# A selective scan and a ternary feed-forward layer on eight cores: places for the lead stage's diagonals, two weight sums moved to ScalarE, and a new order of what stands between the lead stage's steps

### What is the reference?

```python
def selective_scan_layer(x):                       # x (4, 1024, 512), D_STATE = 16
    x_dbl = einsum('bld,ed->ble', x, W_xproj)
    dlt, Bm, Cm = x_dbl[..., :64], x_dbl[..., 64:80], x_dbl[..., 80:]
    delta = softplus(einsum('blr,dr->bld', dlt, W_dt) + b_dt)
    A = -exp(A_log)
    h = exp(delta * A) * h + delta * Bm * x        # over time, for each channel and state
    return einsum('bdn,bn->bd', h, Cm) + x * D_param

def bitlinear(x, w):                               # w ternary: sign(round(w / mean|w|)) * mean|w|
    return einsum('bsd,od->bso', absmax_quant(layer_norm(x)), ternarize_weights(w))

x = x + selective_scan_layer(layernorm(x))
x = x + bitlinear(gelu(bitlinear(layernorm(x), w_fc)), w_proj)
```

### What was edited?

The lead diagonals get a place each, in the memory of `bs`, and are built at the steps of `DIAG_AT`. Two of the three sums of magnitudes that VectorE made (pieces 1 and 3) go to ScalarE. The skip product (u times D) is cut into sixteen pieces that stand behind own runs 12 to 27; the first gather starts the accumulation in its place. The weights' mean is made at step 12 instead of 40 and 49, and projections, softplus, roundings and signs get new step numbers. TensorE's filler transposes ahead of the stage go from 52 to 68.

```diff
-    WARM_UP, WARM_DELTA, WARM_FFN = 30, 52, 26
+    WARM_UP, WARM_DELTA, WARM_FFN = 30, 68, 26
-    POOL_STEPS = [4, 6, 9, 11, 14, 16, 19, 21, 25, 29, 33, 37, 41, 46, 51, 57]
+    POOL_STEPS = [4, 6, 8, 10, 11, 13, 16, 19, 22, 26, 35, 38, 44, 48, 50, 57]
-    ABS_BY_DVE = (0, 1, 3)
+    ABS_BY_DVE = (0,)
     AT = dict(
-        pe_ut0=3, pe_ut1=4, pe_ut2=4, pe_ut3=7, pe_dc0=9, pe_dc1=10, pe_dc2=10, pe_dc3=12, pe_bt=14, pe_z0=17, pe_z1=19,
-        pe_z2=20, pe_z3=21, pe_gamma=40, pe_dut0=52, pe_dut1=53,
-        dve_r0=23, dve_z0=29, dve_r1=30, dve_z1=38, dve_gamma=49,
-        act_lead_dut0=0, act_lead_dut1=0, act_lead_dut2=3, act_lead_dut3=4, act_ut0=8, act_ut1=9, act_dc=14, act_bt=16,
-        act_z0=22, act_e0=24, act_z1=28, act_e1=29, act_ln=39, act_dut0=58, act_dut1=60,
-        abs1=0, abs3=7, round0=55, round1=56, round2=58, round3=61, sign1=56, sign0=62, sign2=62, sign3=62,
-        corr0=31, corr1=35, du0=44, du1=51, ln0=39, ln1=45,
+        pe_ut0=7, pe_ut1=8, pe_ut2=8, pe_ut3=8, pe_dc0=9, pe_dc1=10, pe_dc2=10, pe_dc3=13, pe_bt=17, pe_z0=19,
+        pe_z1=20, pe_z2=25, pe_z3=27, pe_gamma=12, pe_dut0=53, pe_dut1=55, dve_r0=27, dve_z0=33, dve_r1=30, dve_z1=35,
+        dve_gamma=12, act_lead_dut0=0, act_lead_dut1=0, act_lead_dut2=2, act_lead_dut3=2, act_ut0=8, act_ut1=9,
+        act_dc=14, act_bt=18, act_z0=24, act_e0=27, act_z1=31, act_e1=31, act_ln=35, act_dut0=61, act_dut1=61, abs3=1,
+        round0=27, round1=28, round2=46, round3=63, sign0=29, sign1=30, sign2=49, sign3=56, corr0=32, corr1=34, du0=48,
+        du1=52, ln0=38, ln1=46,
     )
+    SKIP_FROM = 12
+    DIAG_AT = [None, None, 8, 11, 11, 17, 21, 21, 24, 33, 39, 54]
+        lead_dg = bs[:, :, :].rearrange("p m f -> p (m f)").rearrange("p (j t q) -> p j t q", j=len(LEAD_DIAG), t=NT)
                 def diagonal(c, j, n):
-                    if j >= 2:
+                    if c == OWN and j >= 2:
                         pool.wait_ge(fill_done, last_fill_of_diag[j - 2] + 1)
-                    nc.gpsimd.tensor_tensor(dg[:, j % 2], ident[:, :].unsqueeze(1).to_broadcast([P, NT, P]),
+                    nc.gpsimd.tensor_tensor(lead_dg[:, j] if c == LEAD else dg[:, j % 2], ident[:, :].unsqueeze(1).to_broadcast([P, NT, P]),
-                    if not pool_turn and a == ND // 2 and n >= 1 and n + 1 < len(LEAD_DIAG):
-                        diagonal(LEAD, n + 1, n + 1)
+                    for j, at in enumerate(DIAG_AT):
+                        if i == at:
+                            diagonal(LEAD, j, LEAD_DIAG[j])
                 magnitudes(ABS_BY_ACT[0])
+                magnitudes(ABS_BY_ACT[1])
-                    for j in ABS_BY_ACT[1:]:
+                    for j in ABS_BY_ACT[2:]:
-                def skip():
-                    pe.wait_ge(skip_dg_ready, 1)
-                    for t in range(NT):
-                        for a in range(ND):
-                            i = nc.tensor.matmul(y[:, t, a * P:(a + 1) * P], ut[:, OWN, a, t * P:(t + 1) * P],
-                                                 skip_dg[:, a], start=(a == 0), stop=False, skip_group_check=True)
-                    i.then_inc(skip_done, 1)
+                def skip(q):
+                    t, a = divmod(q, ND)
+                    if q == 0:
+                        pe.wait_ge(skip_dg_ready, 1)
+                    i = nc.tensor.matmul(y[:, t, a * P:(a + 1) * P], ut[:, OWN, a, t * P:(t + 1) * P],
+                                         skip_dg[:, a], start=False, stop=False, skip_group_check=True)
                 def gather(r):
-                                             ident[:, :], is_transpose=True, start=False,
+                                             ident[:, :], is_transpose=True, start=(s == 0),
-                pe.wait_ge(gam_ready, 1)
-                pe.wait_ge(dut_ready, ND + PAIRS)
-                skip()
                     if r >= BEHIND:
                         gather(r - BEHIND)
+                    if SKIP_FROM <= r < SKIP_FROM + NT * ND:
+                        skip(r - SKIP_FROM)
```

More of the change, by code:

```diff
@@ L269, in user_before @@
             return step_of_direct[-1]
-        last_fill_of_diag = [j * ND + ND - 1 for j in range(len(LEAD_DIAG))] + [fill_of_own[n * ND + ND - 1] for n in OWN_DIAG]
+        last_fill_of_diag = [fill_of_own[n * ND + ND - 1] for n in OWN_DIAG]
         step_of_direct = [i for i, (_, pool_turn, _) in enumerate(lead_steps) if pool_turn]
@@ L544, in _ @@
                         if r == n * ND - 10:
-                            diagonal(OWN, len(LEAD_DIAG) + j, n)
+                            diagonal(OWN, j, n)
                     if r in PROD_BY_POOL:
@@ L661, in scale_b @@
                     if t == 0:
-                        if m >= BS:
+                        if m < BS:
+                            act.wait_ge(fill_done, (m + 1) * ND * NT)
+                        else:
                             act.wait_ge(fill_done, fill_of_own[OWN_SCALED[m - BS] * ND + ND - 1] + 1)
@@ L713, in _ @@
                         act.wait_ge(dsum_ready, a + 1)
+                    elif i == ND:
+                        act.wait_ge(dsum_ready, ND)
                     if pool_turn:
@@ L852, in make_z @@
                     pe.wait_ge(dc_ready, c + 1)
+                    if c == OWN and a == 3:
+                        pe.wait_ge(gam_ready, 1)
                     nc.tensor.matmul(fill[a] if c == LEAD else y[:, a], wdt[:, a * P:(a + 1) * P], dc[:, :],
@@ L869, in own_dut @@
                     pe.wait_ge(z_ready, ND + PAIRS)
-                    if p == 1:
-                        pe.wait_ge(gam_ready, 1)
                     for t in range(2 * p, 2 * p + 2):
@@ L885, in by_diagonal @@
                 def by_diagonal(c, f, j, a):
-                    pe.wait_ge(dg_ready, j + 1)
+                    pe.wait_ge(dg_ready, c * len(LEAD_DIAG) + j + 1)
                     if f < ND:
@@ L891, in by_diagonal @@
                         i = nc.tensor.matmul(fill[bank_of(f)][:, t * P:(t + 1) * P], dut[:, c, t, a * P:(a + 1) * P],
-                                             dg[:, j % 2, t], start=True, stop=True)
+                                             lead_dg[:, j, t] if c == LEAD else dg[:, j % 2, t], start=True, stop=True)
                     i.then_inc(fill_done, 1)
@@ L901, in by_transpose @@
                     i.then_inc(fill_done, 1)
-                def skip():
-                    pe.wait_ge(skip_dg_ready, 1)
-                    for t in range(NT):
-                        for a in range(ND):
-                            i = nc.tensor.matmul(y[:, t, a * P:(a + 1) * P], ut[:, OWN, a, t * P:(t + 1) * P],
-                                                 skip_dg[:, a], start=(a == 0), stop=False, skip_group_check=True)
-                    i.then_inc(skip_done, 1)
+                def skip(q):
[4 more added lines that the diff above has]
+                                         skip_dg[:, a], start=False, stop=False, skip_group_check=True)
+                    if q == NT * ND - 1:
+                        i.then_inc(skip_done, 1)
                 def gather(r):
@@ L914, in gather @@
                     a = s % ND
+                    if r == 0:
+                        pe.wait_ge(dut_ready, ND + PAIRS)
                     pe.wait_ge(*prod_of[r])
@@ L968, in _ @@
                         pe.wait_ge(abs_act, len(ABS_BY_ACT))
-                        pe.wait_ge(z_ready, ND + PAIRS)
+                        pe.wait_ge(ut_ready, ND + PAIRS)
                         nc.tensor.matmul(y[:, 3, 0:CG], ones[:, 0:P], wsum[:, 0:CG], start=True, stop=True).then_inc(gam_psum, 1)
-                pe.wait_ge(gam_ready, 1)
-                pe.wait_ge(dut_ready, ND + PAIRS)
-                skip()
                 def make_fill(r):
@@ L980, in make_fill @@
                     if n in OWN_DIAG:
-                        by_diagonal(OWN, fill_of_own[r], len(LEAD_DIAG) + OWN_DIAG.index(n), a)
+                        by_diagonal(OWN, fill_of_own[r], OWN_DIAG.index(n), a)
                     else:
```

### What did one profiled run look like?

The page is one execution under the profiler, slowest core; times in us unless marked ns, Lnnn a source line. Parts: engine busy times, 40 slices in busy tenths (PEclk is TensorE's granted clock), DMA queues, the critical chain, the costliest instruction groups (busy, mean ns, idle before and its releaser), DMA issues. The chain is left out here.

```text
span 264.3 us, 4571 instructions; the slowest of 8 cores (260.6 to 264.3 us)
## 1 busy us (share of the span) xinstructions
PE 230.7 (87%) x1584; PEld 180.8 (68%) x1584; DVE 222.8 (84%) x363; ACT 193.2 (73%) x311; POOL 170.8 (65%) x190
## 2 busy tenths in 40 slices
PE   6689679999689949779898898988899998899996
PEld 6438579779689939669777796875754444555575
DVE  2769998868799796699999999999999799879441
ACT  1149377789978979999697988988707899895310
POOL 4233887739959990499989999898387883040100
PEclk9999889999799977999999999999999999999999
DMA  7969500000000039996000000000000000000202
GB/s 164 278 249 330 149 1 2 6 0 4 0 1 2 0 105 300 310 312 247 1 0 2 1 2 0 0 2 1 2 1 0 0 2 1 0 2 0 79 10 72
DMA packets 4672, 17.47 MB, mean 66 GB/s; under 512 B 1237, under 2 KB 1493, under 8 KB 2986
## 3 DMA queue, kind: packets, MB, share of 16 engines
q1 hardware_dynamic: 4650, 17.18, 20.7%
HBM read 16.09 MB, written 1.09 MB: 65 GB/s over the span
## 5 line engine op out<-in xcount | busy, mean ns | idle before, releaser
L539 POOL TENSOR_TENSOR pp<-hh,cb 128x512 f32<-128x512 f32 (+1 forms) x62 | 73.5, 1215 | 18.7 <-DVE hh L1264 17.4
L648 ACT ACTIVATE w<-delta,neg_a 128x512 f32<-128x512 f32 x64 | 45.4, 713 | 9.4 <-DVE hh L1264 9.0
L917 PE MATMUL y<-ident,pp 128*128 128x128 f32 x256 | 42.0, 282 | 10.3 <-POOL pp L539 6.2
L891 PE MATMUL dbu<-dg,dut 128*128 128x128 f32 x320 | 44.0, 291 | 1.9 <-DVE w L1238 1.8
L891 PEld LDWEIGHTS dbu<-dg,dut 128*128 128x128 f32 x320 | 41.9, 207 | 4.4 <-issue 4.4
L1264 DVE TENSOR_TENSOR_SCAN hh<-w,hst,aux 128x512 f32<-128x512 f32 (+1 forms) x40 | 42.8, 1099 | 0.8 <-POOL pp L539 0.5
L917 PEld LDWEIGHTS y<-ident,pp 128*128 128x128 f32 x256 | 27.9, 141 | 20.2 <-POOL pp L539 17.6
L1264 DVE TENSOR_TENSOR_SCAN hh<-w,hst,dbu 128x512 f32<-128x512 f32 (+1 forms) x32 | 36.8, 1189 | 2.9 <-PE dbu L899 2.9
L665 ACT ACTIVATE bs<-dut,bt 128x512 f32<-128x512 f32 x48 | 33.7, 708 | 0.0
L891 PE MATMUL aux<-dg,dut 128*128 128x128 f32 x192 | 27.6, 290 | 6.7 <-POOL dg L482 4.0
L648 ACT ACTIVATE w<-dsum,neg_a 128x512 f32<-128x512 f32 x48 | 31.8, 709 | 0.4 <-DVE dsum L1155 0.4
(11 more groups left out here) (179 smaller groups left out, 424.2 us busy)
## 6 DMA issues: line engine op xcount, KB each, us to landing
cb<-in_w_pieces SPq DMA_DIRECT2D x4, 1024.0 KB, 10.4
cb<-c_dram SPq DMA_DIRECT2D x4, 1024.0 KB, 8.2
xl<-in_x_lead SPq DMA_DIRECT2D x4, 256.0 KB, 4.1
xo<-in_x_own SPq DMA_DIRECT2D x2, 512.0 KB, 9.6
hh<-b_dram SPq DMA_DIRECT2D x1, 1024.0 KB, 7.4
work_lead<-in_w_pieces SPq DMA_DIRECT2D x1, 1024.0 KB, 10.7
dsum<-in_w_pieces SPq DMA_DIRECT2D x1, 1024.0 KB, 13.9
xl<-in_w_pieces SPq DMA_DIRECT2D x1, 1024.0 KB, 16.8
```

The source lines that it names most:

```text
L539: nc.gpsimd.tensor_tensor(pp[:, r % 4, lo:hi], hh[:, r % 4, lo:hi], cb[:, n // per, n % per * CH + lo:n % per * CH + hi], ALU.mult).then_i ...
L648: nc.scalar.activation(da[:, g % DA], source, ACT.Exp, scale=neg_a[:, a, n:n + 1]).then_inc(exp_ready, 1)
L891: i = nc.tensor.matmul(fill[bank_of(f)][:, t * P:(t + 1) * P], dut[:, c, t, a * P:(a + 1) * P], dg[:, j % 2, t], start=True, stop=True)
L917: i = nc.tensor.matmul(y[:, t, a * P:(a + 1) * P], pp[:, r % 4, t * P:(t + 1) * P], ident[:, :], is_transpose=True, start=False, stop=(s = ...
```

### How fast was the old version?

| | us |
|---|---|
| median of 3 runs | 265.96 (265.13 to 266.15) |
| the profiled execution | 266.09 |
| its span on the slowest core | 264.3 |
| spans of the eight cores | 260.6 to 264.3 |
| TensorE busy | 230.7 (87%) |
| VectorE busy | 222.8 (84%) |
| ScalarE busy | 193.2 (73%) |
| GpSimd busy | 170.8 (65%) |

### What did the forecast say?

Four in-order queues waiting for one another were taken to bound the lead stage. Skip 2.94, diagonal 3.96 and sum 2.28 made 9.2 us, 7.5 net after give-back: a stage of about 62 us, 258.5 us in all, range 254.5 to 262.5.

### Faster or slower?

The edit saved 3.6% of the run time.

The changed kernel takes 256.0 us against 265.7 (medians of runs in alternation): a ratio of 0.9637, 95% interval 0.9615 to 0.9659, so 9.6 us less. One execution took 266.9 us with cores 4 to 7 at a lower clock (0.89 to 0.96) and is left out of the ratio. The profiled execution's slowest core is core 3 with a span of 254.2 us (core 0 with 264.3 before).

What follows compares the result with a forecast made beforehand.

Steps and rivals of the forecast that it cites:

- What bounds the stage: Lead stage, 69.76 us: no single engine bounds it; four queues, each in its own order, wait for one another.
- The skip product: End of lead stage: 3.74 us on TensorE ahead of the first own fill; strewing it saves the first scan's 2.94 us wait.
- forecast give-back: Own stage: the strewn skip products may cost TensorE up to 1 us.
- The wait for a diagonal: End of lead stage: TensorE waits 3.96 us for a diagonal GpSimd could not make sooner; own places save 3.96 us.
- The sum of magnitudes inside the steps: Lead steps: a third weight sum takes 2.28 us of VectorE; giving it to ScalarE saves 2.28 us.
- The other sum: Another weight sum on VectorE, just ahead of the lead steps; named, with no size in the forecast sum.
- The floor of 61 us: Lead stage: ScalarE, already busy 59.74 us, takes a sum just after the first step; stage hardly ends below about 61 us.
- The rival: Lead stage: new order only moves waits, ScalarE's early sum holds first steps; 266 to 267 us; within 0.5% 0.05, slower 0.03.

### Why was the prediction right in direction and size, and where its sum was wrong?

The forecast was 258.5 us, 254.5 to 262.5; the kernel takes 256.0 (ratio 0.9637). Faster was right, the range held, and the time came out 2.5 us lower than said.

The main cause: the lead stage, from VectorE's first step to the first own scan, shrank from 69.8 to 60.4 us on the slowest core, and it begins 2.5 us earlier; up to 1.6 us of this is lost again in the own stage. Of the 9.4 us one half (4.75) is time for which VectorE is no longer busy, above all a weight sum (2.28) and a sign pair that GpSimd no longer holds up (2.38). The other half (4.62) is waits that it no longer has. Part of those go with TensorE's clock: in the kernel before one core had 0.97 over the stage and took 66.9 us, those with 0.93 took 69.5 to 70.0 with the same waits of TensorE; in the changed kernel all eight have 1.00. No single part does it. Taken back one at a time, the diagonals' own places cost 4.7 us, the new order 4.6 (roundings and signs alone 2.6), the two sums 1.6, the strewn skip product 1.5. These add up to 12.4, more than the 9.6 us gained, so they hang together: taking back the places, for one, also makes VectorE collide with GpSimd.

- **What bounds the stage** was said to be four queues that wait for one another, with no single engine full. The runs fit that: undoing a part in TensorE's queue (skip), in GpSimd's (places) or in VectorE's and GpSimd's (roundings and signs) lengthened the stage, and putting sums back on VectorE delayed its start. No run changes ScalarE's queue alone.
- **The skip product** was counted with 2.94 us, the first scan's wait for its fill. The lead stage did gain that: with the block put back it took 63.4 us instead of 60.4. The forecast give-back of up to 1 us in the own stage was 0.8 to 0.9 us on cores with the full clock, 1.6 on three cores where the clock fell at that stage's start. Net 1.5 us.
- **The wait for a diagonal** of TensorE was counted with 3.96 us, as if it lay on the path whole. The size is near what was measured (3.8 us, or 3.5 by the ratio, with own places alone added to the kernel before), but the step was wrong in kind, and that the size fits is luck: during most of the wait VectorE was busy with its signs, and with own places TensorE still waits 2.98 us, for VectorE. At equal TensorE clock the places are worth 1.4 to 2.1 us there; the rest goes with the clock, 0.93 to 0.95 in the stage on seven of eight cores before, 0.97 on all with the places. With the new order around them they are worth more, 4.4 us of the stage at the full clock, as without them GpSimd's waits push its work into VectorE's additions (2.22 and 2.67 us instead of 1.22).
- **The sum of magnitudes inside the steps** was counted with 2.28 us. That term was wrong: with both sums back on VectorE the stage took 59.85 us, not longer than 60.4, as VectorE was idle 2.22 us less in it. The other sum, just ahead of the first step, was named but not counted and is the one that paid: with it the first step came at 36.96 to 37.94 us, against 35.0 to 35.7 without it. That one was worth about what had been counted for the other is luck.
- **The floor of 61 us** for the stage, read from ScalarE's 59.74 us of busy time in the kernel before plus a sum just after the first step, was a little too high. ScalarE's 59.74 us also held the start of its work for the own stage, which ran while the skip block held TensorE; without the block ScalarE is busy 56.88 us in 60.39, with the block put back 59.88. And the sum ran at 32.97 us, ahead of the first step, where ScalarE waited 1.58 us with the sums back on VectorE.
- **What the sum left out** is the new order's effect on VectorE's own work. The first pair of sign operations took 4.64 us before and 2.26 after, 2.38 us less. Put back to their old steps, roundings and signs alone made the pair 4.64 us again and the stage 1.8 us longer. It also left out TensorE's clock.

The Trainium skill, on the page "VectorE: DVE Perf Modes", section "Side-by-side: where the cycles go for N=2048 bf16", gives about 1224 ns for 2048 bf16 elements in the two-element mode and 693 ns in the four-element mode. The traces agree for a sign pair with GpSimd idle: 1.22 to 1.23 us from f32 to f16, and 0.69 to 0.70 from f16 to f16. The Trainium skill's page "SBUF — State Buffer", section "Who interferes with whom", says: "Issue order, not op shape, decides who blocks." The traces agree. A sign that started 0.06 us after a GpSimd product ended 1.09 us behind that product's end; an addition that started 0.10 us before a GpSimd rounding kept its 1.22 us, and the rounding took 2.96 instead of 1.97.

The rival, that the new order only moves the waits and ScalarE's early sum holds the first steps, did not come true. VectorE does wait 0.91 us for a decay at the third step, but that decay came no sooner (37.18 instead of 36.98 us) with the sums back on VectorE.

What stays open: why the clock fell on cores 2, 3 and 7 at the start of the changed kernel's own stage (0.61 to 0.63 from 99 to 103 us) and held on the others, with the same work and nearly the same waits; how the 4.6 us of the old order divide beyond the roundings and signs, and how much of them is the clock; and what the weights' earlier mean and the sixteen further filler transposes are worth by themselves, as no run took either back alone.

### What carries over to other kernels?

Where several in-order queues feed one another and none is full, price a part by what the queue it frees does next: a sum moved off VectorE was worth about 2 us ahead of the first step, and showed no worth among the steps, where VectorE was idle for longer than the sum takes. A buffer ring that makes one engine wait also shifts that engine's later work, and the shift can collide with another engine far from the ring; a place for each is cheap where a later stage's memory is still free. Look at one instruction's duration at several places of the trace: the same sign took 0.69 and 2.35 us, and here a new order removed the difference.

### What was not expected of the hardware?

- VectorE and GpSimd make each other wait by whole instructions: VectorE's sign of 2048 elements took 0.69 or 2.35 us, its addition of 1024 elements 1.22, 2.22 or 2.67, GpSimd's rounding 1.97 or 2.94 to 2.96, by who started first.
- TensorE's clock falls in short waits, and on some cores only. After a wait of 2.98 us sixteen matmuls took 3.65 us instead of 1.95 on one core, and after a wait of 2.92 us in another kernel 2.02. These are the two levels, 1.2 and 2.4 GHz. In the kernel before the clock fell behind the same wait of 2.5 us on six cores of eight and held on two. As the kernel's time is that of its slowest core, a gap in which the clock may fall costs as soon as one core takes the fall: with roundings and signs alone at their old steps two cores of eight lost the clock in the lead stage, and one of these, which had also started the stage later, set the time.
- The Trainium skill, page "TensorE: Matmul & The Clock Gate", section "What's actually happening", puts it so: "the default state is throttled, and activity releases the throttle". The traces agree in part: in the changed kernel's lead stage, with no wait of TensorE among the steps above 1.74 us, the clock was 1.00 on all eight cores. At the start of its own stage, behind a wait of 1.67 us, it fell on three, so the length of a wait alone did not decide it.
